# Local layers: inverse roots moved ahead of the residual's addition, value projection moved ahead of the second half of queries and keys

## The chip, the cores and the metric

One core of a Trainium2 chip runs the whole program. The metric is the device time of one execution in microseconds (us), the median of several runs. A profiled execution of the same program gives the rows that are read below.

## The reference, cut to what matters

The program computes two blocks. The first adds a gated delta rule and six local layers to a normalised input of 2 x 1024 rows of 128. The change touches only the six local layers:

```
for i in range(6):
    x = attn(shift_tokens(x)) + x          # 16 heads of 64, windows of 32 keys looking back one window
    x = ffn(shift_tokens(x)) + x           # layer norm, 128 -> 2*341, gelu gate, 341 -> 128
attn: q, k, v = x @ Wqkv
      q, k = l2norm(q)*qs, l2norm(k)*ks    # needs 1/sqrt of a sum of squares for each head
      q, k = rotary(q), rotary(k)
      out  = softmax(8 q k^T, masked) v;  return out @ Wo
```

Everything is float32. The second block (windowed attention and a mixture of columns) and the delta rule are unchanged.

## The kernel before

The local layers work on tiles of 128 rows: 16 tiles in a layer, 96 in all. They are software-pipelined: slot n issues the late parts of tile n-1, the scores and softmax of tile n, the turning (transposing) of queries and keys of tile n+1, and the projection, rotation and norms of tile n+2. There are slots from -3 to 101. Each engine has its own in-order list of what it does in a slot, written out by hand (TensorE from L1183, ScalarE from L1321, VectorE from L1519, GpSimd from L1601), and engines meet through semaphores.

A group of four tiles shares one feed-forward pass, spread over slots, so slots come in four kinds that repeat. I name them by what they add: the **narrow slot** (narrow L1162 and feed_back L1476 of one group, and group_in L1134 of the next), the **moments slot** (moments L1428 and normed L1464), the **norm slot** (turn_norm L1144 and the first gates), the **gates slot** (the other gates and linears, product L1468).

What an ordinary slot holds, engine by engine, before the change:

- TensorE: project(n+2, 1) into bank A[1], masks and scores(n) into S, turn_probs(n-1) into T[0] and T[1], project(n+2, 2), values(n-1) into O, turn_qk(n+1, 0) and (n+1, 1) into T, project(n+2, 3), turn_qk(n+1, 2) and (n+1, 3), project_v(n+1) into O, output(n-1) into T[0], project(n+3, 0). turn_qk(2) may begin when ScalarE has emptied T[0] of part 0; output (L1116) may begin when ScalarE has emptied T[0] of part 2; project_v (L1026) when O is emptied by keep_oT.
- ScalarE: square (L1241) of every projected quarter, keep_pT, exps(n), keep_oT(n-1), keep_qkT (L1265) for the four quarters, keep_v (L1279), and gelu with its table load. The third square stands between keep_qkT(1) and keep_qkT(2).
- VectorE: rope(n+2, j) for j = 0 to 3 (L1361: two products at L1371 and L1377 that read the projection from PSUM and a table from SBUF, and a sum of squares at L1381), soft_shift(n) (L1384: L1386, L1390), sums(n) (L1393: L1397 and the reciprocal L1399), add_back(n-1) (L1422: L1425, L1426, which wait for output), inverse_roots (L1401: eleven tiny steps on 128x36 in SBUF, L1414 to L1419, each waiting for the one before), normed (L1466), and product. After the roots it tells GpSimd (L1420).
- GpSimd: scale(n+1) (L1563, four products at L1570, waiting for the roots), keys_before, add_turned(n+2, j) (L1559, L1561), probs(n) (L1585, L1589: the exponentials times the reciprocals, both in SBUF), and in sixteen slots of the later layers a table product (L1595).
- SyncE: eight DMAs a slot that spread the values into windows (L980 to L986), after both halves of keep_v.

The order around the change, on VectorE:

```
if has(n): soft_shift(n)
if has(n + 2): rope(n + 2, 2)
if has(n): sums(n)
if has(n + 2): rope(n + 2, 3)
if has(n - 1): add_back(n - 1)
...
inverse_roots(n, n + 2)
```

Of the kernel before, what the change touches and what calls it, by code (L numbers as in the profile page):

```python
# [873 lines left out]
def local_layers(nc, x, h0, ident, identb, dram):  # L874

    with ExitStack() as ctx:
# [79 lines left out]
        def has(m):  # L956
            return 0 <= m < TILES
# [51 lines left out]
        def _(pe):  # L1009
# [16 lines left out]
            def project_v(m):  # L1026
                for e in range(2):
                    if m >= 2:
                        pe.wait_ge(oT_rdy, 2 * (m - 2) + e + 1)
                    elif m == 1:  # L1030
                        pe.wait_ge(v_rdy, e + 1)
                    pe.matmul(O[e][:], cols(m), w_of(m)[:, C_V + 512 * e:C_V + 512 * e + 512],  # L1032
                              start=True, stop=True).then_inc(v_done, 1)
# [69 lines left out]
            def turn_qk(m, c):  # L1103
                pe.wait_ge(qk_rdy, 4 * m + c + 1)
                if c < 2:
                    if m >= 2:
                        pe.wait_ge(pT_rdy, 2 * (m - 2) + c + 1)
                    elif m == 1:
                        pe.wait_ge(qkT_rdy, c + 3)
                else:  # L1110
                    pe.wait_ge(qkT_rdy, 4 * m + c - 1)
                for i in range(4):
                    last = pe.transpose(T[c % 2][:, P * i:P * i + P], qk[:, c, P * i:P * i + P], ident[:])  # L1113
                last.then_inc(qkT_done, 1)
# [68 lines left out]
            for n in range(FIRST_SLOT, LAST_SLOT + 1):  # L1183
                if group_at(n, 3) is not None:
                    k = group_at(n, 3)
                    pe.wait_ge(gl_rdy, 3 * k + 1)
                    gates(k, 2)
                    pe.wait_ge(gl_rdy, 3 * k + 2)
                    linears(k, 0)
                if has(n + 2):  # L1190
                    project(n + 2, 1)
                if has(n):
                    masks(n)
                if group_at(n, 4) is not None:
                    narrow(group_at(n, 4))
                if has(n):
                    scores(n, range(HP))
                if group_at(n, 2) is not None:
                    turn_norm(n, group_at(n, 2))
                if has(n - 1):  # L1200
                    turn_probs(n - 1, 0)
                    turn_probs(n - 1, 1)
                if has(n + 2):
                    project(n + 2, 2)
                if has(n - 1):
                    values(n - 1)
                if has(n + 1):
                    turn_qk(n + 1, 0)
                    turn_qk(n + 1, 1)
                if has(n + 2):  # L1210
                    project(n + 2, 3)
                if has(n + 1):
                    turn_qk(n + 1, 2)
                    turn_qk(n + 1, 3)
                    project_v(n + 1)
                if has(n - 1):
                    output(n - 1)
                if group_at(n, 0) is not None:
                    group_in(n, group_at(n, 0))
                if group_at(n, 2) is not None:  # L1220
                    k = group_at(n, 2)
                    pe.wait_ge(xnT_rdy, k + 1)
                    for i in range(2):
                        bank_free(n, i)
                        gates(k, i)
                if group_at(n, 3) is not None:
                    k = group_at(n, 3)
                    bank_free(n, 0)
                    bank_free(n, 1)
                    pe.wait_ge(u_rdy, 3 * k + 1)  # L1230
                    pe.wait_ge(gl_rdy, 3 * k + 3)
                    linears(k, 1)
                    linears(k, 2)
                if group_at(n, 4) is not None and group_at(n, 4) >= GROUPS - 4:
                    turn_back(n, group_at(n, 4))
                if has(n + 3):
                    project(n + 3, 0)

        @block.scalar
        def _(act):  # L1240
# [80 lines left out]
            for n in range(FIRST_SLOT, LAST_SLOT + 1):  # L1321
                if group_at(n, 3) is not None:
                    gelu(group_at(n, 3), 2)
                if has(n + 2):
                    square(n + 2, 1)
                if group_at(n, 2) is not None:
                    k = group_at(n, 2)
                    if k % 4 == 0 and k >= 8:
                        act.wait_ge(w_ld[(k // 4) % 2], w_need(k // 4))
                    keep_norm(k)  # L1330
                if has(n - 1):
                    keep_pT(n - 1, 0)
                    keep_pT(n - 1, 1)
                if has(n + 2):
                    square(n + 2, 2)
                if has(n):
                    exps(n)
                if has(n - 1):
                    keep_oT(n - 1)
                if has(n + 1):  # L1340
                    keep_qkT(n + 1, 0)
                    keep_qkT(n + 1, 1)
                if has(n + 2):
                    square(n + 2, 3)
                if has(n + 1):
                    keep_qkT(n + 1, 2)
                    keep_qkT(n + 1, 3)
                    keep_v(n + 1)
                if group_at(n, 0) is not None:
                    keep_x(group_at(n, 0))  # L1350
                if group_at(n, 2) is not None:
                    for i in range(2):
                        gelu(group_at(n, 2), i)
                if has(n + 3):
                    square(n + 3, 0)
                if group_at(n, 1) is not None:
                    normed(n, group_at(n, 1))

        @block.vector
        def _(dve):  # L1360
# [103 lines left out]
            def normed(n, k):  # L1464
                r = rn[n % 2][:, 2 * HEADS:]
                dve.scalar_tensor_tensor(shift[:], mv[:, :, 0], -1.0, r, ALU.mult, ALU.mult).then_inc(shift_rdy, 1)  # L1466
# [52 lines left out]
            for n in range(FIRST_SLOT, LAST_SLOT + 1):  # L1519
                if has(n + 2):  # L1520
                    rope(n + 2, 0)
                if group_at(n, 1) is not None:
                    edge_back(group_at(n, 1))
                    moments(n, group_at(n, 1))
                if group_at(n, 3) is not None:
                    product(group_at(n, 3), 0)
                if has(n + 2):
                    rope(n + 2, 1)
                if group_at(n, 4) is not None:
                    feed_back(group_at(n, 4))  # L1530
                if has(n):
                    soft_shift(n)
                if has(n + 2):
                    rope(n + 2, 2)
                if has(n):
                    sums(n)
                if has(n + 2):
                    rope(n + 2, 3)
                if has(n - 1):
                    add_back(n - 1)  # L1540
                if has(n + 2):
                    if group_at(n, 1) is not None:
                        dve.wait_ge(var_rdy, group_at(n, 1) + 1)
                    inverse_roots(n, n + 2)
                elif group_at(n, 1) is not None:
                    dve.wait_ge(var_rdy, group_at(n, 1) + 1)
                    lone_roots(group_at(n, 1))
                if group_at(n, 1) is not None:
                    normed(n, group_at(n, 1))
                if group_at(n, 3) is not None:  # L1550
                    product(group_at(n, 3), 1)
                    product(group_at(n, 3), 2)
                if group_at(n, 4) is not None and group_at(n, 4) >= GROUPS - 4:
                    result(group_at(n, 4))
# [3 lines left out]
        def _(pool):  # L1558
# [42 lines left out]
            for n in range(FIRST_SLOT, LAST_SLOT + 1):  # L1601
                if has(n + 1):
                    scale(n + 1)
                    if (n + 1) % 2 == 0:
                        keys_before(n + 1)
                if has(n + 2):
                    for j in range(3):
                        add_turned(n + 2, j)
                if has(n):
                    probs(n)  # L1610
                if has(n + 2):
                    add_turned(n + 2, 3)
                layer, t = n // NT + 1, n % NT
                if n >= NT and 2 <= t < 6 and layer < DEPTH:
                    table(layer, t - 2)
# [631 lines left out]
```

## Time and profile before

| what | us |
|---|---|
| median of 3 runs | 3628.23 |
| lowest, highest | 3626.58, 3634.66 |
| the profiled execution's own time | 3630.9 |
| its span, first to last instruction | 3629.1 |
| granted TensorE clock, mean | 0.882 |

The span has 94714 instructions. Busy over the span: TensorE 3050.2 us (84%), VectorE 2179.8 (60%), ScalarE 1501.6 (41%), GpSimd 1487.1 (41%). The local layers take the stretch from about 1058 to 2930 us. Read a busy share with care: the engines of this stage take turns in a chain, so an engine can set the pace without being busy all the time. A timeline row gives start, length, engine, line and operation, what it writes and reads, and in brackets how long the engine stood idle before it and what ended that.

### The profile page before, as it was taken

How to read it: one execution, taken by the hardware profiler on the slowest of the kernel's cores; microseconds unless marked ns; L12 is line 12 of the kernel's file. 1: busy time of each engine (PE TensorE's matmuls, PEld its weight loads, DVE VectorE, ACT ScalarE, POOL GpSimd, SP SyncE). 2: the span in 40 equal slices, each digit the busy share in tenths (PEclk: the TensorE clock that was granted, in tenths of full speed). 3: DMA queues.
4: the chain of work that ended last, by engine and by line, in shares of the span. 5: the costliest groups of instructions: out<-in, count | busy, mean ns of one | idle time of the engine just before them, and what ended most of it. 6: DMA issues, size and time to landing. Idle time of an engine off the chain costs nothing. (4 is left out here: it accounts for less than half of the span.)

```text
span 3629.1 us, 94714 instructions
## 1 busy us (share of the span) xinstructions
PE 3050.2 (84%) x39263; PEld 2180.7 (60%) x39263; DVE 2179.8 (60%) x4245; ACT 1501.6 (41%) x2550; POOL 1487.1 (41%) x1462
## 2 busy tenths in 40 slices
PE   4769999999758888888888888888888859888876
PEld 1158888888735555555555555555556625555544
DVE  6832222222138787778778888878887734656622
ACT  3522222222214555555555555555555523444420
POOL 0043333333226555655655665565555502222100
PEclk9977777777759999999999999999999978999975
DMA  0000000000021112212121221212111100000000
GB/s 26 0 6 0 0 0 0 0 0 0 14 86 53 41 40 58 65 46 57 53 59 44 57 70 42 57 53 60 41 46 44 42 22 1 0 0 0 0 9 12
DMA packets 60543, 109.42 MB, mean 30 GB/s; under 512 B 14467, under 2 KB 18581, under 8 KB 59301
## 3 DMA queue, kind: packets, MB, share of 16 engines
q1 hardware_dynamic: 59668, 103.40, 10.1%
q8 instruction: 260, 4.26, 0.5%
q10 hardware_dynamic: 528, 1.05, 0.1%
q14 instruction: 87, 0.70, 0.1%
HBM read 29.43 MB, written 1.05 MB: 8 GB/s over the span
## 5 line engine op out<-in xcount | busy, mean ns | idle before, releaser
L1561 POOL TENSOR_TENSOR l_rot_a<-l_rot_a,l_rot_b 128x512 f32<-128x512 f32 x384 | 484.9, 1271 | 247.1 <-DVE l_rot_b L1377 244.9
L1570 POOL TENSOR_TENSOR l_qk<-l_rot_a,l_rn 128x512 f32<-128x512 f32 x384 | 388.3, 1042 | 429.0 <-DVEq L1420 394.5
L1023 PE MATMUL l_A<-l_wts,l_H 128*128 128x512 f32 x768 | 393.5, 610 | 29.2 <-ACT l_H L1320 21.1
L1113 PE MATMUL l_T<-ident,l_qk 128*128 128x128 f32 x1536 | 230.5, 296 | 128.2 <-ACT l_qT L1277 125.7
L1246 ACT ACTIVATE l_sq<-l_A 128x512 f32<-128x512 f32 x384 | 231.2, 602 | 227.5 <-PE l_A L1023 227.5
L1371 DVE TENSOR_TENSOR l_rot_a<-l_A,l_tab 128x512 f32<-128x512 f32 x384 | 263.3, 686 | 90.7 <-ACT l_sq L1246 84.1
L1113 PEld LDWEIGHTS l_T<-ident,l_qk 128*128 128x128 f32 x1536 | 178.7, 150 | 214.1 <-issue 204.8
L1377 DVE TENSOR_TENSOR l_rot_b<-l_A,l_tab 128x512 f32<-128x512 f32 x384 | 261.0, 680 | 0.0
L1381 DVE TENSOR_REDUCE l_ss<-l_sq 128x8 f32<-128x512 f32 x384 | 259.1, 675 | 0.0
L1098 PEld LDWEIGHTS l_O<-l_pT,l_vw 64*64 64x64 f32 x9216 | 197.1, 138 | 94.8 <-ACT l_pT L1252 82.8
L1923 POOL TENSOR_TENSOR a_qz<-a_qT,a_heads 128x128 f32<-128x128 f32 x256 | 96.5, 399 | 357.4 <-PE a_s L1748 333.5
L1832 ACT ACTIVATE a_pr<-a_s,a_negmax 128x384 f32<-128x384 f32 x256 | 134.5, 576 | 229.6 <-DVE a_negmax L1875 229.6
L1875 DVE TENSOR_REDUCE a_negmax<-a_s 128x2 f32<-128x768 f32 x128 | 122.4, 956 | 172.1 <-PE a_s L1748 171.8
L664 DVE TENSOR_TENSOR c_kt_in<-c_kt_in,c_g 128x384 f32<-128x384 f32 x80 | 44.3, 554 | 302.0 <-PE c_g L561 302.0
L1123 PEld LDWEIGHTS l_T<-l_oT,l_wts 128*128 128x128 f32 x1536 | 191.8, 196 | 54.0 <-issue 51.3
L1098 PE MATMUL l_O<-l_pT,l_vw 64*64 64x32 f32 x9216 | 210.6, 223 | 13.0 <-issue 8.7
L1589 POOL TENSOR_TENSOR l_pn<-l_sd,l_rs 128x1024 f32<-128x1024 f32 x96 | 182.6, 1902 | 89.4 <-DVE l_rs L1399 89.4
L1032 PE MATMUL l_O<-l_wts,l_H 128*128 128x512 f32 x384 | 210.4, 676 | 0.0
L1098 PE MATMUL l_O<-l_pT,l_vn 64*64 64x32 f32 x3072 | 194.9, 221 | 2.5 <-issue 2.1
L1252 ACT ACTIVATE l_pT<-l_T 128x512 f32<-128x512 f32 x192 | 104.0, 594 | 222.8 <-PE l_T L1067 222.8
L1744 PE MATMUL a_s<-a_kT,a_qz 128*128 (+1 forms) x512 | 193.1, 500 | 0.4 <-ACT a_v L1818 0.4
L1023 PEld LDWEIGHTS l_A<-l_wts,l_H 128*128 128x128 f32 x768 | 130.1, 195 | 105.1 <-issue 80.4
(353 smaller groups left out, 6549.1 us busy)
## 6 DMA issues: line engine op xcount, KB each, us to landing
l_vw<-l_vn SPq DMA_DIRECT2D x384, 128.0 KB
l_vw<-l_vn SPq DMA_DIRECT2D x360, 64.0 KB
l_wts<-in_l_wts SPq DMA_DIRECT2D x18, 650.0 KB, 5.3
l_tab<-in_l_tables SPq DMA_DIRECT2D x6, 1024.0 KB, 5.1
l_wts<-in_l_wts SPq DMA_DIRECT2D x6, 635.5 KB, 4.4
a_mask<-in_a_mask SPq DMA_DIRECT2D x1, 1024.0 KB
result<-x SPq DMA_DIRECT2D x1, 1024.0 KB, 5.1
d_w_qkv<-in_d_w_qkv SPq DMA_DIRECT2D x1, 864.0 KB, 4.4
```

Of the source, the lines that this page charges most:

```text
L1023: pe.matmul(A[j % 2][:], cols(m), w_of(m)[:, C_QKV + 512 * j:C_QKV + 512 * j + 512], start=True, stop=True).then_inc(pq_done, 1)
L1032: pe.matmul(O[e][:], cols(m), w_of(m)[:, C_V + 512 * e:C_V + 512 * e + 512], start=True, stop=True).then_inc(v_done, 1)
L1098: last = pe.matmul(O[bank][DH * half:DH * half + DH, P * i + WIN * wd:P * i + WIN * wd + WIN], keys, pT[r, pair, WIN * wd:WIN * wd + WIN], ...
L1113: last = pe.transpose(T[c % 2][:, P * i:P * i + P], qk[:, c, P * i:P * i + P], ident[:])
L1123: last = pe.matmul(T[0][:, 0:P], w_of(m)[:, C_WO + D * pair:C_WO + D * pair + D], oT[:, pair, :], start=(pair == 0), stop=(pair == HP - 1))
L1246: act.activation(sq[:, j % 2, :], A[j % 2][:], ACT.Square).then_inc(sq_rdy, 1)
L1371: dve.tensor_tensor(rot_a[p][:, j, :].rearrange("p (a d) -> p a d", d=DH), src.rearrange("p (a d) -> p a d", d=DH), table[:, a, t:t + 1, : ...
L1377: dve.tensor_tensor(rot_b[:, j, :].rearrange("p (a e d) -> p a e d", a=8, e=2), swapped, sins.to_broadcast([P, 8, 2, DH // 2]), ALU.mult). ...
L1381: dve.tensor_reduce(ss[p][:, 8 * j:8 * j + 8], sq[:, j % 2, :].rearrange("p (a d) -> p a d", d=DH), AX, ALU.add).then_inc(ss_rdy, 1)
L1561: pool.tensor_tensor(rot_a[m % 2][:, j, :], rot_a[m % 2][:, j, :], rot_b[:, j, :], ALU.add).then_inc(rot_rdy, 1)
L1570: pool.tensor_tensor(qk[:, j, :].rearrange("p (a d) -> p a d", d=DH), rot_a[p][:, j, :].rearrange("p (a d) -> p a d", d=DH), rn[p][:, 8 * ...
L1744: pe.matmul(s_ps[p % 2][:, e, 0:SPAN], qz[:, 2 * p + e, :], kT[:, bass.ds(t * P, SPAN)], start=True, stop=False, skip_group_check=True)
```

## The change

Four moves, no instruction added or removed.

- TensorE issues project_v(n+1) ahead of turn_qk(n+1, 2) and (n+1, 3) instead of behind them; ScalarE accordingly runs keep_v(n+1) ahead of keep_qkT(n+1, 2) and (n+1, 3).
- VectorE runs rope(n+2, 3) ahead of sums(n) instead of behind it.
- VectorE runs inverse_roots and normed ahead of add_back(n-1) instead of behind it.
- GpSimd runs add_turned(n+2, 3) ahead of probs(n) instead of behind it.

```diff
--- before.py
+++ after.py
@@ -1210,9 +1210,9 @@
                 if has(n + 2):
                     project(n + 2, 3)
                 if has(n + 1):
+                    project_v(n + 1)
                     turn_qk(n + 1, 2)
                     turn_qk(n + 1, 3)
-                    project_v(n + 1)
                 if has(n - 1):
                     output(n - 1)
                 if group_at(n, 0) is not None:
@@ -1343,9 +1343,9 @@
                 if has(n + 2):
                     square(n + 2, 3)
                 if has(n + 1):
+                    keep_v(n + 1)
                     keep_qkT(n + 1, 2)
                     keep_qkT(n + 1, 3)
-                    keep_v(n + 1)
                 if group_at(n, 0) is not None:
                     keep_x(group_at(n, 0))
                 if group_at(n, 2) is not None:
@@ -1532,12 +1532,10 @@
                     soft_shift(n)
                 if has(n + 2):
                     rope(n + 2, 2)
+                if has(n + 2):
+                    rope(n + 2, 3)
                 if has(n):
                     sums(n)
-                if has(n + 2):
-                    rope(n + 2, 3)
-                if has(n - 1):
-                    add_back(n - 1)
                 if has(n + 2):
                     if group_at(n, 1) is not None:
                         dve.wait_ge(var_rdy, group_at(n, 1) + 1)
@@ -1547,6 +1545,8 @@
                     lone_roots(group_at(n, 1))
                 if group_at(n, 1) is not None:
                     normed(n, group_at(n, 1))
+                if has(n - 1):
+                    add_back(n - 1)
                 if group_at(n, 3) is not None:
                     product(group_at(n, 3), 1)
                     product(group_at(n, 3), 2)
@@ -1604,12 +1604,10 @@
                     if (n + 1) % 2 == 0:
                         keys_before(n + 1)
                 if has(n + 2):
-                    for j in range(3):
+                    for j in range(4):
                         add_turned(n + 2, j)
                 if has(n):
                     probs(n)
-                if has(n + 2):
-                    add_turned(n + 2, 3)
                 layer, t = n // NT + 1, n % NT
                 if n >= NT and 2 <= t < 6 and layer < DEPTH:
                     table(layer, t - 2)
```

## Rows read from the trace of the kernel before

**Rows 1.** Windows: start:end, length, busy of each engine (instructions), PEclk, DMA share, GB/s

```profile
1058.00:2930.00 1872.00, 1632.82 (x30364) 1085.07 (x30365) 1483.92 (x3160) 998.35 (x1696) 1087.63 (x931) 0.96 0.18 51
```

**Rows 2.** Waits in the local layers: engine, what, who ended it: total us, times, longest

```profile
DVE l_H L1425 <- PE l_T L1123: 239.5, 96, 8.6
...
PE l_T L1113 <- ACT l_qT L1277: 125.7, 65, 4.3
```

**Rows 3.** Timeline of VectorE: the end of a moments slot, then a norm slot

```profile
1898.54 0.69 DVE L1371 TENSOR_TENSOR l_rot_a<-l_A,l_tab 128x512 f32<-128x512 f32 x1 [0.35 <-ACT l_sq L1246]
...
1904.05 0.28 DVE L1425 TENSOR_TENSOR l_H<-l_T,l_H 64x128 f32<-64x128 f32 x1 [3.62 <-PE l_T L1123]
...
1907.31 1.05 DVE L1466 SCALAR_TENSOR_TENSOR l_shift<-l_mv,l_rn 128x4 f32<-128x4 f32 x1
1908.39 0.69 DVE L1371 TENSOR_TENSOR l_rot_a<-l_A,l_tab 128x512 f32<-128x512 f32 x1
...
1910.55 0.69 DVE L1371 TENSOR_TENSOR l_rot_a<-l_A,l_tab 128x512 f32<-128x512 f32 x1 [0.28 <-ACT l_sq L1246]
...
1914.74 0.68 DVE L1371 TENSOR_TENSOR l_rot_a<-l_A,l_tab 128x512 f32<-128x512 f32 x1
...
1916.53 1.21 DVE L1397 TENSOR_REDUCE l_rs<-l_sd 128x16 f32<-128x1024 f32 x1
1917.77 0.25 DVE L1399 RECIPROCAL l_rs<-l_rs 128x16 f32<-128x16 f32 x1
1918.38 0.69 DVE L1371 TENSOR_TENSOR l_rot_a<-l_A,l_tab 128x512 f32<-128x512 f32 x1 [0.36 <-ACT l_sq L1246]
...
1922.17 0.28 DVE L1425 TENSOR_TENSOR l_H<-l_T,l_H 64x128 f32<-64x128 f32 x1 [1.91 <-PE l_T L1123]
...
1922.80 0.18 DVE L1414 TENSOR_SCALAR l_ss<-l_ss 128x36 f32<-128x36 f32 x1
...
1925.09 0.20 DVE L1419 SCALAR_TENSOR_TENSOR l_rn<-l_rn_t,l_rn 128x36 f32<-128x36 f32 x1
1925.50 0.69 DVE L1371 TENSOR_TENSOR l_rot_a<-l_A,l_tab 128x512 f32<-128x512 f32 x1 [0.21 <-ACT l_sq L1246]
```

**Rows 4.** Timeline of ScalarE: the same slot, and the exponential of the next

```profile
1914.86 1.06 ACT L1256 ACTIVATE l_sd<-l_sd 128x1024 f32<-128x1024 f32 x1 [1.74 <-DVE l_sd L1390]
...
1917.73 0.62 ACT L1246 ACTIVATE l_sq<-l_A 128x512 f32<-128x512 f32 x1
...
1932.96 1.06 ACT L1256 ACTIVATE l_sd<-l_sd 128x1024 f32<-128x1024 f32 x1
```

**Rows 5.** Timeline of TensorE, the same slot: values and output

```profile
1918.47 1.88 PE L1032 MATMUL l_O<-l_wts,l_H 128*128 128x512 f32 x4
1920.19 1.95 PE L1123 MATMUL l_T<-l_oT,l_wts 128*128 128x128 f32 x16
```

**Rows 6.** Timeline of GpSimd, the same slot, and the scale ahead of it

```profile
1907.30 4.04 POOL L1570 TENSOR_TENSOR l_qk<-l_rot_a,l_rn 128x512 f32<-128x512 f32 x4 [5.90 <-DVEq L1420]
...
1918.10 1.90 POOL L1589 TENSOR_TENSOR l_pn<-l_sd,l_rs 128x1024 f32<-128x1024 f32 x1 [0.74 <-DVE l_rs L1399]
```

**Rows 7.** Timeline of GpSimd, an early slot where the roots met it

```profile
1101.13 1.26 POOL L1561 TENSOR_TENSOR l_rot_a<-l_rot_a,l_rot_b 128x512 f32<-128x512 f32 x1
```

**Rows 8.** Timeline of VectorE, the same moment

```profile
1101.03 0.18 DVE L1414 TENSOR_SCALAR l_ss<-l_ss 128x36 f32<-128x36 f32 x1
1101.24 1.20 DVE L1415 SCALAR_TENSOR_TENSOR l_rn<-l_ss,l_magic 128x36 int32<-128x36 int32 x1
```

**Rows 9.** One line, VectorE L1415: count, duration ns min/median/max, first and last start

```profile
L1415 DVE SCALAR_TENSOR_TENSOR l_rn<-l_ss,l_magic x96: 195/196/1200, 1075.7 to 2884.3; 128x36 int32<-128x36 int32 x96
```

**Rows 10.** The same of GpSimd L1595

```profile
L1595 POOL TENSOR_TENSOR l_tab<-l_tab,l_scales x24: 1260/1264/1277, 1048.5 to 2420.8; 128x512 f32<-128x512 f32 x24
```

**Rows 11.** Timeline of VectorE, a moments slot

```profile
1966.39 0.85 DVE L1438 TENSOR_SCALAR l_ss<-l_mv 128x4 f32<-128x4 f32 x1
```

**Rows 12.** Timeline of VectorE, a gates slot: the subtraction ahead of the exponential

```profile
1931.01 1.23 DVE L1390 TENSOR_TENSOR l_sd<-l_S,l_mx 128x1024 f32<-128x1024 f32 x1
```

## The prediction

> **What bounds the kernel now.** I read the windows first. In the local layers TensorE is busy 1632.82 of 1872 us and VectorE 1483.92 [rows 1]; neither is full, so the pace may be set by a chain that passes between them. The waits say where. VectorE waits before each of the 96 additions to the residual (L1425), 239.5 us in all, and TensorE waits 125.7 us for the turned queries to leave T[0] [rows 2].
>
> The timelines turn this into a loop. Call X the start of rope 3. In the norm slot X is 1918.38. It had to wait for the third square, and the sums' reciprocal had ended at 1918.02 [rows 3, 4]. Output begins at 1920.19 [rows 5], the addition at 1922.17 after an idle 1.91 us, the roots at 1922.80, and the next tile's rope 0 at 1925.50 [rows 3]. So X to the next rope 0 is 7.12 us, 3.79 of it to the addition. The other half, rope 0 (1908.39) to X, is 9.99 us: ropes 0 and 1, the two softmax steps, then on ScalarE the exponential (1914.86) and its copies up to the square at 1917.73 [rows 3, 4]. A closed ring, VectorE, ScalarE, TensorE, VectorE, paces a slot. The end of the moments slot differs: X 1898.54, addition 1904.05, rope 0 at 1908.39 [rows 3], 9.85 us.
>
> **The ring after the change, part by part.** All four moves leave instruction counts and DMAs alone, so I only ask what is late next.
>
> - *Values ahead of the second half.* Before, value products start at 1918.47 and output 1.72 us later [rows 5]. After, they fill the time in which TensorE waits for T[0]. But output now needs T[0] of quarter 2, whose copy stands behind two value copies on ScalarE. By the same lengths the output starts about X + 1.6 instead of X + 1.8, with an idle of some 0.5 us ahead of it. SyncE's spreading DMAs start about a microsecond earlier and are needed a slot later: nothing.
> - *Roots ahead of the addition.* The addition's wait of 1.91 us vanishes in the ring: it would come last, when the output is long done. This alone saves.
> - *Rope 3 ahead of the sums.* Before, the sums (1916.53 to 1918.02, 1.49 us with the reciprocal) filled the time until the square [rows 3]. After, they come behind X. A rope takes 1.79 us (1914.74 to 1916.53 [rows 3]), so the reciprocal ends at R = X + 1.79 + 1.49 = X + 3.28.
> - *GpSimd.* The weights (L1589) started 0.08 us after the reciprocal and took 1.90 us [rows 3, 6]. Before, the roots came 4.7 us after that start (1922.80). After, they start together with it.
>
> The last point decides. Both the roots and the weights read two operands from SBUF. Rows show what happens when such a pair meets. At 1101.13 GpSimd began an addition of 1.26 us; the root step at 1101.24 took 1.20 us, though its median is 0.196, and ended at 1102.44, 0.05 us behind GpSimd's 1102.39 [rows 7 to 9]. The same is seen each period at 1907.31: 1.05 us for a 128x4 operation that began with the first 1.04 us scaling product [rows 3, 6]. The first root step, 0.18 us, may get in ahead of it; the second waits. The price of the meeting per slot is bounded below by nothing (VectorE gets through) and above by the full 1.90 plus that step's 0.14; I take R + 1.98 for the weights' end, R + 2.03 for the second step's end, since both met pairs behaved so.
>
> The Trainium skill, "SBUF — State Buffer", section "SBUF: two separate sides", says that the port pair which VectorE and GpSimd share is an exclusive lock that the first comer keeps for its whole instruction; by that rule GpSimd too would wait for the first root step, and 96 x 0.14 = 13 us would be added to my sum.
>
> Eleven root steps last 2.49 us (1922.80 to 1925.29 [rows 3]), 0.23 a step. Behind the second, nine remain: 9 x 0.23 = 2.07, end at R + 4.10. About 0.2 us later comes the addition, 0.63 us (1922.17 to 1922.80), and rope 0 starts at R + 4.93 = X + 8.21. That is 8.21 - 7.12 = **+1.09 us** in each of three slots of a period. In the moments slot, normed adds 1.08 (1907.31 to 1908.39) before the addition: X + 9.29 instead of 9.85, **-0.56**.
>
> Three gains elsewhere in the ring. The addition between roots and rope 0 moves the moments' last step 0.6 us later against GpSimd's scaling; that step took 0.85 us beside it [rows 11], and would now come as the scaling ends: **-0.60**. In the gates slot the exponential started at 1932.96 though its input ended at 32.24 [rows 4, 12]; ScalarE was loading a table, which a slower ring covers: **-0.67**. In the norm slot the wait of 0.28 at rope 1 goes [rows 3]: **-0.28**.
>
> Sum of a period: 3 x 1.09 - 0.56 - 0.60 - 0.67 - 0.28 = +1.16 us. With 24 groups some 23 periods run at full pace: +27 us. The period shown holds 3.62 + 3 x 1.91 = 9.35 us of waits for the addition, 24 of them 224, while the row has 239.5 [rows 2, 3]; part of the extra 15 us is in full slots and is saved too, I take 5: +22. Sixteen table products of GpSimd, 1.26 us each [rows 10], now follow the weights directly and meet the roots again: +20. Together **+42 us** on the profiled execution's 3630.9, 3672.9; it stands 2.7 us above the median 3628.23, so 3670.
>
> TensorE and GpSimd don't reach the ring. The value products need the copy that precedes the turned queries, and scores are needed a slot later. TensorE waits in turn_probs until add_back is done, in the moments slot about 1 us, but the square that sets X comes 4 us later than its projection by these lengths. The weights end at R + 2, the next use on TensorE is over 5 us on.
>
> **The rivals.**
>
> 1. *VectorE isn't held.* The roots, if not stopped, end at R + 2.53 and rope 0 starts at X + 6.64: -0.48 in three slots, 6.64 + 1.08 - 9.85 = -2.13 in the fourth, -0.60 and -0.28 as above, the table load stays. -4.45 x 23 = -102 us, and no table cost: 3526. For it speaks that I never see the weights themselves meet the roots; against it, both kinds of meeting seen. 0.13.
> 2. *Held for less.* At 1101.03 a first step ran in 0.18 us while the weights' record still had 0.14 us to go, and steps might slip in between weights and table. Then 96 x 0.14 = 13 us and the 20 us of the tables go: 3637. 0.11.
> 3. *T[0] joins the ring.* If keep_v in front of the key copies delays output past X + 7.4, when the roots end, its 0.55 us come on top: 96 x 0.55 = 53, 3723. By my sum output ends near X + 3.6, far from it. 0.05.
> 4. *The ring isn't the bound and the relief of TensorE's waits counts*, 125.7 us at most, less 50 for the new wait at output: 3552. The constant 3.79 and 1.91 speak against it. 0.03.
>
> **How the numbers follow.** Forecast 0.68: 3670, and by its own bounds (0.2 us a slot either way over 96) 3650 to 3690. The range goes to rivals 2 and 3 at a distance, 3625 to 3705, and leaves rivals 1, 4 and most of 3 out, near 2 in 10. A measurement of this kernel can tell some 0.2%, 7 us. Faster by more: rivals 1 and 4 and a little, 0.17. Within: part of rival 2, 0.07. Slower: the rest, 0.76.
>
> **What would show it.** In the changed profile L1415 should take about 1.9 us in nearly every slot instead of 0.196, and end with L1589; L1417 should take some 1.4 us in sixteen slots. VectorE's wait before L1425 should be near zero, the wait before rope 3 some 1.8 us, ended by the square. TensorE's wait at L1113 should shrink and one at L1123 appear. X to rope 0 should be 8.2 us. A median of L1415 near 0.2, or a wait left at L1425, makes the forecast wrong.

## The result, and the profile after

The changed kernel takes 3675.91 us (median of 4 runs, 3671.05 to 3678.74) beside 3627.40 for the kernel before. The ratio is 1.0135, with a 95% interval of 1.0119 to 1.0151: slower by 1.35%. The profiled execution spans 3675.2 us, 46.1 more than before.

The page of the changed kernel begins with span and busy time:

```profile
span 3675.2 us, 94714 instructions
...
PE 3075.2 (84%) x39263; PEld 2181.5 (59%) x39263; DVE 2328.8 (63%) x4245; ACT 1490.5 (41%) x2550; POOL 1493.8 (41%) x1462
```

The work is the same, yet VectorE is busy 2328.8 us instead of 2179.8: 149 us that no instruction was added for. That alone points to instructions that last longer. The waits of the local layers (engine, what waited, who ended it: total us, times, longest), to be set beside [rows 2]:

```profile
DVE l_rot_a L1371 <- ACT l_sq L1246: 199.0, 97, 20.6
...
PE l_O L1032 <- ACT l_oT L1263: 70.7, 29, 3.4
...
PE l_O L1165 <- DVE l_u L1473: 46.2, 23, 3.0
PE l_T L1123 <- ACT l_kT L1277: 44.0, 88, 0.7
...
DVE l_H L1425 <- PE l_T L1123: 11.6, 3, 8.6
```

The wait for the output is gone (239.5 us before, 11.6 now). In its place VectorE waits 199.0 us for the square ahead of rope 3, where the sums used to lie. In the kernel before that row was:

```profile
DVE l_rot_a L1371 <- ACT l_sq L1246: 84.1, 141, 20.4
```

Now VectorE from one rope 3 to the next rope 0, in the moments slot; [rows 3] are the same operations of before:

```profile
1922.62 0.69 DVE L1371 TENSOR_TENSOR l_rot_a<-l_A,l_tab 128x512 f32<-128x512 f32 x1 [1.77 <-ACT l_sq L1246]
...
1924.42 1.21 DVE L1397 TENSOR_REDUCE l_rs<-l_sd 128x16 f32<-128x1024 f32 x1
1925.67 0.25 DVE L1399 RECIPROCAL l_rs<-l_rs 128x16 f32<-128x16 f32 x1
1925.84 0.12 DVE L1414 TENSOR_SCALAR l_ss<-l_ss 128x36 f32<-128x36 f32 x1
1925.99 0.20 DVE L1415 SCALAR_TENSOR_TENSOR l_rn<-l_ss,l_magic 128x36 int32<-128x36 int32 x1
1926.23 1.78 DVE L1417 TENSOR_TENSOR l_rn_t<-l_rn 128x36 f32<-128x36 f32 x1
1928.04 0.20 DVE L1418 TENSOR_TENSOR l_rn_t<-l_rn_t,l_ss 128x36 f32<-128x36 f32 x1
...
1929.65 0.20 DVE L1419 SCALAR_TENSOR_TENSOR l_rn<-l_rn_t,l_rn 128x36 f32<-128x36 f32 x1
1930.00 1.05 DVE L1466 SCALAR_TENSOR_TENSOR l_shift<-l_mv,l_rn 128x4 f32<-128x4 f32 x1
1930.98 0.28 DVE L1425 TENSOR_TENSOR l_H<-l_T,l_H 64x128 f32<-64x128 f32 x1
...
1931.59 0.69 DVE L1371 TENSOR_TENSOR l_rot_a<-l_A,l_tab 128x512 f32<-128x512 f32 x1
```

and GpSimd beside it:

```profile
1923.99 1.28 POOL L1561 TENSOR_TENSOR l_rot_a<-l_rot_a,l_rot_b 128x512 f32<-128x512 f32 x1 [2.38 <-DVE l_rot_b L1377]
1926.00 1.95 POOL L1589 TENSOR_TENSOR l_pn<-l_sd,l_rs 128x1024 f32<-128x1024 f32 x1 [0.73 <-DVE l_rs L1399]
1929.99 4.05 POOL L1570 TENSOR_TENSOR l_qk<-l_rot_a,l_rn 128x512 f32<-128x512 f32 x4 [2.04 <-DVEq L1420]
```

Read them together. The reciprocal ends at 1925.92. Two root steps pass, the third (L1417, 1926.23) lasts 1.78 us and ends at 1928.01, just behind the weights, which end at 1927.95. Then the steps run at 0.23 us again. X to rope 0 is 8.97 us here, and 7.99 in a plain slot:

```profile
1941.21 0.69 DVE L1371 TENSOR_TENSOR l_rot_a<-l_A,l_tab 128x512 f32<-128x512 f32 x1 [1.77 <-ACT l_sq L1246]
...
1949.20 0.69 DVE L1371 TENSOR_TENSOR l_rot_a<-l_A,l_tab 128x512 f32<-128x512 f32 x1
```

How often that happens stands in the rows of the single lines (count, ns min/median/max, first and last start). L1417 and L1418 run three times a slot, so a median says little and the maximum much; over all 96 slots, 92 have one L1417 of 1.78 us, and 16 have an L1418 of 1.19 us, each ending with one of the sixteen table products (counted from the trace, an operation longer than its minimum by 0.1 us or more):

```profile
L1415 DVE SCALAR_TENSOR_TENSOR l_rn<-l_ss,l_magic x96: 195/197/199, 1075.3 to 2933.2; 128x36 int32<-128x36 int32 x96
...
L1417 DVE TENSOR_TENSOR l_rn_t<-l_rn x288: 195/197/1785, 1075.6 to 2936.4; 128x36 f32<-128x36 f32 x144
...
L1418 DVE TENSOR_TENSOR l_rn_t<-l_rn_t,l_ss x288: 195/196/1201, 1075.8 to 2936.6; 128x36 f32<-128x36 f32 x144
```

In the kernel before no L1417 was stopped:

```profile
L1417 DVE TENSOR_TENSOR l_rn_t<-l_rn x288: 195/196/199, 1075.9 to 2885.9; 128x36 f32<-128x36 f32 x144
```

Not everything on VectorE is stopped. The sums (L1397, 1924.42) run beside GpSimd's addition in 1.21 us, as in [rows 3], and rope 0 at 1931.59 runs beside the scaling in 0.69 us. Over the whole changed kernel L1397 takes 1.21 to 1.22 us and L1371 0.67 to 0.69.

I paired every start of rope 3 with the next start of rope 0 for slots 5 to 89 in both traces. The mean lengths, in us:

| slot | rope 0 to X, before | after | X to rope 0, before | after |
|---|---|---|---|---|
| narrow | 11.35 | 12.11 | 7.22 | 8.20 |
| moments | 11.71 | 11.75 | 10.02 | 9.15 |
| norm | 10.13 | 9.69 | 7.11 | 8.20 |
| gates | 11.04 | 10.48 | 8.49 | 9.53 |

The period grows from 77.07 to 79.11 us. Nearly 23 periods of 2.04 us are the 46 us. These are mean lengths, and they hold the sixteen table stops; where I compare a plain slot with the forecast below, I take 7.99 us, the median.

### The profile page after: what moved, and what is told of

It reads as the page before. It is cut to its first block and busy times, and to the rows that moved or that the text cites. A ratio compares the mean times of both kernels' runs of the same rounds, so it can differ in the third digit from the quotient of the medians.

```text
span 3675.2 us, 94714 instructions
## 1 busy us (share of the span) xinstructions
PE 3075.2 (84%) x39263; PEld 2181.5 (59%) x39263; DVE 2328.8 (63%) x4245; ACT 1490.5 (41%) x2550; POOL 1493.8 (41%) x1462
## 3 DMA queue, kind: packets, MB, share of 16 engines
q10 hardware_dynamic: 528, 1.05, 0.1%
HBM read 29.43 MB, written 1.05 MB: 8 GB/s over the span
## 5 line engine op out<-in xcount | busy, mean ns | idle before, releaser
L1371 DVE TENSOR_TENSOR l_rot_a<-l_A,l_tab 128x512 f32<-128x512 f32 x384 | 263.1, 685 | 201.9 <-ACT l_sq L1246 199.0
L1123 PE MATMUL l_T<-l_oT,l_wts 128*128 128x128 f32 x1536 | 196.4, 281 | 46.5 <-ACT l_kT L1277 44.0
L1113 PEld LDWEIGHTS l_T<-ident,l_qk 128*128 128x128 f32 x1536 | 183.0, 147 | 70.9 <-issue 66.4
L1589 POOL TENSOR_TENSOR l_pn<-l_sd,l_rs 128x1024 f32<-128x1024 f32 x96 | 187.1, 1949 | 82.9 <-DVE l_rs L1399 82.9
L1123 PEld LDWEIGHTS l_T<-l_oT,l_wts 128*128 128x128 f32 x1536 | 180.9, 193 | 66.7 <-issue 64.0
L1113 PE MATMUL l_T<-ident,l_qk 128*128 128x128 f32 x1536 | 215.2, 285 | 3.1 <-ACT l_qT L1277 1.7
L1098 PE MATMUL l_O<-l_pT,l_vw 64*64 64x32 f32 x9216 | 206.2, 221 | 11.2 <-issue 6.8
L1417 DVE TENSOR_TENSOR l_rn_t<-l_rn 128x36 f32<-128x36 f32 x288 | 202.2, 702 | 9.8
```

What stands on the lines that cost most here:

```text
L1098: last = pe.matmul(O[bank][DH * half:DH * half + DH, P * i + WIN * wd:P * i + WIN * wd + WIN], keys, pT[r, pair, WIN * wd:WIN * wd + WIN], ...
L1123: last = pe.matmul(T[0][:, 0:P], w_of(m)[:, C_WO + D * pair:C_WO + D * pair + D], oT[:, pair, :], start=(pair == 0), stop=(pair == HP - 1))
L1371: dve.tensor_tensor(rot_a[p][:, j, :].rearrange("p (a d) -> p a d", d=DH), src.rearrange("p (a d) -> p a d", d=DH), table[:, a, t:t + 1, : ...
L1417: step(dve.tensor_tensor(t, y, y, ALU.mult), 3 * i + 3)
```

## The experiments

Each kernel ran beside the kernel before on the same chip; ratios are to that kernel. Those built on the changed kernel should be compared with its 1.0135.

**weights_held.** The changed kernel; GpSimd waits until the roots are done:

```diff
                 if has(n):
+                    if has(n + 2):
+                        pool.wait_ge(rn_rdy, n + 3)
                     probs(n)
```

> The changed kernel, but GpSimd's weights (L1589) wait until the roots are done, so the two never run together. My theory, that the meeting of roots and weights at SBUF sets the loss: the long root step (1.78 us) falls to 0.2, X to the next rope 0 falls from 8.0 to about 6.4 us, the table products no longer stop a step, and normed now meets the weights instead of the scaling (up to 1.9 us instead of 1.05). 4 x 1.6 - 0.85 = 5.5 us a period, 23 periods, and 16 us for the tables: about 3676 - 142 = 3534, up to 3560 if TensorE takes over somewhere. Rival, that the loss is the order itself (the sums now stand behind rope 3, exposed): no change, 3676, as nothing of VectorE's order moves.

Measured: 3542.68 us, ratio 0.9763 (0.9730 to 0.9795). One wait added to GpSimd takes off 3.7% of the time. The lines of roots and normed:

```profile
L1417 DVE TENSOR_TENSOR l_rn_t<-l_rn x288: 195/196/199, 1071.3 to 2794.1; 128x36 f32<-128x36 f32 x144
...
L1466 DVE SCALAR_TENSOR_TENSOR l_shift<-l_mv,l_rn x24: 163/1910/1914, 1197.2 to 2844.5; 128x4 f32<-128x4 f32 x24
```

Of all root steps only two are longer than 0.2 us (0.76 us each, at L1414), and normed, which now starts beside the weights, takes 1.91 us instead of 1.05. X to rope 0 is 6.40 us in the narrow slot (median). VectorE's order wasn't touched, so the order by itself isn't the loss against the kernel before; the meeting is. By mean lengths the period falls from 79.11 to 73.33 us, and 5.6 of these 5.8 us come off X to rope 0.

**sums_back.** The changed kernel with two of its moves undone:

```diff
+                if has(n):
+                    sums(n)
                 if has(n + 2):
                     rope(n + 2, 3)
-                if has(n):
-                    sums(n)
...
-                    for j in range(4):
+                    for j in range(3):
                         add_turned(n + 2, j)
                 if has(n):
                     probs(n)
+                if has(n + 2):
+                    add_turned(n + 2, 3)
```

> The changed kernel with the sums again ahead of rope 3 on VectorE and the weights again ahead of the last addition on GpSimd; roots ahead of the residual and values first are kept. My theory: the weights end about X + 1.6, so only GpSimd's last addition (1.27 us, to X + 2.9) meets the roots, which start at X + 1.8: one root step of about 1.1 us, X to rope 0 about 6.1 us (before 7.12, after 8.0). Some 6 us a period less than before: about 3500, range 3480 to 3545. Rival, that the roots ahead of the residual are what costs: stays above 3627.

Measured: 3500.07 us, ratio 0.9653 (0.9615 to 0.9691).

```profile
L1414 DVE TENSOR_SCALAR l_ss<-l_ss x96: 183/882/912, 1069.7 to 2750.6; 128x36 f32<-128x36 f32 x96
```

Now it is the first root step that is stopped, for 0.88 us instead of 0.18, by the end of GpSimd's last addition (in the trace it ends 0.04 us behind it). X to rope 0 is 6.07 us in the narrow slot by the median. I had put the stopped step at about 1.1 us. L1414 reads and writes one SBUF tensor only (each of the other ten steps has two inputs), and it is stopped all the same.

**swap_alone.** The kernel before with only those two moves made (the diff above, reversed, on the kernel before).

> The kernel before with only two moves: rope 3 ahead of the sums, last addition ahead of the weights. The residual still comes ahead of the roots. My theory: roots start at X + 4.4 and are stopped by the rest of the weights, to X + 5.3: a step of about 0.8 us in three slots of four, X to rope 0 about 7.95, +58 us, tables +17, table load of ScalarE covered -14: about 3688. Rival, that the sums' exposure itself costs its 1.49 us in each slot: +143, 3770. Rival, that these two moves are harmless: 3627.

Measured: 3682.55 us, ratio 1.0143 (1.0108 to 1.0177).

```profile
L1414 DVE TENSOR_SCALAR l_ss<-l_ss x96: 119/898/944, 1074.7 to 2936.8; 128x36 f32<-128x36 f32 x96
```

A stop of 0.7 us in three slots of four, X to rope 0 7.83 by the median in the narrow slot where I had 7.95. So the swap alone is as slow as the whole change, and on top of it the roots' and the values' moves together bring nothing that can be told apart: 1.0143 without them, 1.0135 with them. The traces say why. In a plain slot of the kernel before, VectorE stands idle 1.91 us ahead of the addition. With the swap the sums fill most of that time, and 0.49 us of idle time is left:

```profile
1946.44 0.28 DVE L1425 TENSOR_TENSOR l_H<-l_T,l_H 64x128 f32<-64x128 f32 x1 [0.49 <-PE l_T L1123]
```

So in a plain slot the roots' move has only 0.49 us left to save, and it costs more than that: behind the addition the roots meet the tail of the weights (0.72 us longer than normal), ahead of it they meet nearly all of them (1.58). The moments slot, where 2.5 us of idle time is left with the swap and hardly a root step is stopped (L1414 takes 0.26 us by the mean), gains by the move instead.

**values_alone.** The kernel before with TensorE's and ScalarE's move:

```diff
+                    project_v(n + 1)
                     turn_qk(n + 1, 2)
                     turn_qk(n + 1, 3)
-                    project_v(n + 1)
...
+                    keep_v(n + 1)
                     keep_qkT(n + 1, 2)
                     keep_qkT(n + 1, 3)
-                    keep_v(n + 1)
```

> The kernel before with only TensorE's and ScalarE's move: values projected and copied ahead of the second half of queries and keys. My theory: TensorE's wait of 125.7 us at L1113 nearly vanishes, a wait of 40 to 50 us for T[0] appears at L1123, output starts about 0.2 us earlier against X and 0.5 in the moments slot, so the ring gains 1.2 us a period: about 3600. Rival, that the T[0] wait eats it all: 3627, or slower by up to 0.5 us a slot, 3675.

Measured: 3618.16 us, ratio 0.9959 (0.9941 to 0.9977): 0.4% faster, less than the 0.8% I gave it.

```profile
DVE l_H L1425 <- PE l_T L1123: 220.2, 96, 9.3
...
PE l_O L1032 <- ACT l_oT L1263: 69.7, 28, 3.3
...
PE l_T L1123 <- ACT l_kT L1277: 39.5, 87, 0.7
```

The wait at L1113 is gone from the list, one of 69.7 us ahead of the values and one of 39.5 us for T[0] came. The addition starts 4.0 us behind X in the narrow and norm slots (3.8 to 3.9 before) and 4.5 in the moments slot (5.7 before), mean values. I had the sign wrong for the narrow and norm slots: output starts 1.95 and 1.97 us behind X there, where it started 1.88 and 1.81 us behind it. I put that down to the new wait for the copy out of T[0]; no run separates it. Only in the gates slot does output start 0.1 us earlier.

**roots_alone.** The kernel before with only the roots moved:

```diff
-                if has(n - 1):
-                    add_back(n - 1)
...
                     inverse_roots(n, n + 2)
...
                     normed(n, group_at(n, 1))
+                if has(n - 1):
+                    add_back(n - 1)
```

> The kernel before with one move: roots and normed ahead of the residual's addition. Sums ahead of rope 3, weights ahead of the last addition, values behind the keys, as before. My theory: GpSimd's last addition, to X + 2.9, stops the first root step, roots end about X + 5.1, and output, done at X + 3.8, is no longer waited for: X to rope 0 about 6.1 us, 6.9 in the moments slot, as in sums_back. What sums_back had beyond this is the values' move, which is off the ring now: 3500 to 3515. Rival, that the values' move is needed for the gain (TensorE's 126 us at L1113 are then the bound): 3560 or more.

Measured: 3506.97 us, ratio 0.9648 (0.9631 to 0.9666), the same as sums_back within the intervals. TensorE still waits 104.1 us at L1113:

```profile
PE l_T L1113 <- ACT l_qT L1277: 104.1, 70, 3.9
```

So losing it isn't needed for the gain. VectorE isn't free of what stands behind output, though: rope 0 of the norm slot stands idle 0.89 us on average for the square of project(n+3, 0) (0.75 in sums_back).

**add_held.** sums_back, and GpSimd's last addition waits for the roots too:

```diff
                     probs(n)
                 if has(n + 2):
+                    pool.wait_ge(rn_rdy, n + 3)
                     add_turned(n + 2, 3)
```

> sums_back, and GpSimd's last addition also waits until the roots are done, so that nothing of GpSimd meets the roots. My theory: X to rope 0 falls from 6.1 to about 5.2 us; normed meets that addition (1.27 us) instead of a scaling product (1.05). 3 x 0.85 + 0.6 = 3.2 us a period, -70 us, if VectorE's ring still is the bound: 3430. TensorE is busy 67 of the 71.6 us of a period by then, so it may take over: up to 3480. Rival, that the holding only shifts the loss to the scaling and the queries: no change, 3500.

Measured: 3470.03 us, ratio 0.9544 (0.9525 to 0.9564), the fastest of all.

```profile
L1414 DVE TENSOR_SCALAR l_ss<-l_ss x96: 182/183/186, 1074.7 to 2721.2; 128x36 f32<-128x36 f32 x96
```

No root step is stopped. But X to rope 0 did not fall to 5.2 us; its medians are 6.2 to 6.9. VectorE in one slot:

```profile
1806.15 0.69 DVE L1371 TENSOR_TENSOR l_rot_a<-l_A,l_tab 128x512 f32<-128x512 f32 x1 [0.35 <-ACT l_sq L1246]
...
1808.14 0.18 DVE L1414 TENSOR_SCALAR l_ss<-l_ss 128x36 f32<-128x36 f32 x1
...
1810.77 0.28 DVE L1425 TENSOR_TENSOR l_H<-l_T,l_H 64x128 f32<-64x128 f32 x1
...
1811.96 0.69 DVE L1371 TENSOR_TENSOR l_rot_a<-l_A,l_tab 128x512 f32<-128x512 f32 x1 [0.59 <-ACT l_sq L1246]
```

Rope 0 stands idle 0.59 us ahead of its start, for a square of ScalarE, and with it for project(n+3, 0), which TensorE issues behind output. So the ring now goes through TensorE and ScalarE again: X to rope 0 is 5.81 us here, and 6.85 in the norm slot (median). That is why some 30 to 40 us came of the 70 that I had forecast; the bound of 3480 for this case held.

One comparison more: in add_held and in weights_held hardly a root step is stopped, but add_held has the sums ahead of rope 3, as in the kernel before. It is 2.2% faster (0.9544 against 0.9763). So the exposed sums cost something too: by mean lengths X to rope 0 is 0.2 to 0.8 us shorter in the three slots without normed. In the moments slot it is 1.8 us shorter, 0.6 of them because normed takes 1.28 us beside the last addition and 1.91 beside the weights.

**held_values_back.** add_held with the values' move undone.

> add_held with the values again behind the second half of queries and keys, as in the kernel before. In add_held rope 0 no longer waits for roots or addition in most slots but for the square of project(n+3, 0), which TensorE issues behind output. If the values' move delays output against X (4.03 us to the addition where the kernel before has 3.79), undoing it brings the square 0.2 us earlier in three slots, but the wait at L1113 returns, nearly 4 us in the moments slot. My theory: the moments slot decides, 1 us a period lost against 0.6 gained: 3470 + 10 = 3480. Rival: the values' move is a loss in this version: 3455.

Measured: 3481.31 us, ratio 0.9594 (0.9563 to 0.9624). The intervals just overlap; the values' move is worth about 0.5% here, at the edge of what can be told. The time came out as I had forecast, the split didn't: by mean lengths of X to rope 0 the moments slot loses 0.33 us and not 1, the norm slot 0.13, and only the narrow slot gains (0.34).

**weights_halved.** The changed kernel with the weights as two operations:

```diff
-                pool.tensor_tensor(pn[:].rearrange("p a e k -> p e a k"), sd[m % 2][:].rearrange("p (e a) k -> p e a k", e=2),
...
-                                   ALU.mult).then_inc(p_rdy, 1)
+                for e in range(2):
+                    last = pool.tensor_tensor(pn[:].rearrange("p a e k -> p e a k")[:, e:e + 1],
...
+                                              ALU.mult)
+                last.then_inc(p_rdy, 1)
```

> The changed kernel with the weights as two GpSimd operations of half the columns, about 1 us each. If whichever holds SBUF keeps it for one whole instruction, root steps are stopped twice for some 0.8 us, by the first half and by the second, with one step let through between them: about the same total, 3676 (up to 16 us less if more steps pass). Rival, that a root step is merely slowed while GpSimd runs, in proportion: every root step in those 2 us is longer by the same factor, none is stopped for 0.8.

Measured: 3670.72 us, ratio 1.0110 (1.0083 to 1.0137), not told apart from the changed kernel. VectorE, then GpSimd (two operations merged in one row):

```profile
1940.76 0.20 DVE L1415 SCALAR_TENSOR_TENSOR l_rn<-l_ss,l_magic 128x36 int32<-128x36 int32 x1
1940.99 0.92 DVE L1417 TENSOR_TENSOR l_rn_t<-l_rn 128x36 f32<-128x36 f32 x1
1941.95 0.97 DVE L1418 TENSOR_TENSOR l_rn_t<-l_rn_t,l_ss 128x36 f32<-128x36 f32 x1
1942.95 0.20 DVE L1419 SCALAR_TENSOR_TENSOR l_rn<-l_rn_t,l_rn 128x36 f32<-128x36 f32 x1
```

```profile
1940.77 2.09 POOL L1590 TENSOR_TENSOR l_pn<-l_sd,l_rs 128x512 f32<-128x512 f32 x2 [0.74 <-DVE l_rs L1399]
```

Two root steps are stopped, 0.92 and 0.97 us, and the next ones take 0.20. A slowdown in proportion would have stretched all of them. One root step was let through between GpSimd's two halves, and the next was stopped again; it is so in 92 of 96 slots.

**product_first.** The changed kernel with the gates slot's two products ahead of the addition:

```diff
-                if has(n - 1):
-                    add_back(n - 1)
                 if group_at(n, 3) is not None:
                     product(group_at(n, 3), 1)
                     product(group_at(n, 3), 2)
+                if has(n - 1):
+                    add_back(n - 1)
```

> The changed kernel with the two products of the gates slot ahead of the residual's addition. For the miss in the narrow slot, which grew by 0.8 us where I forecast nothing: if narrow starts late because the products stand behind roots and addition, it now starts 0.6 us earlier, the wait before L1494 (9.2 us) goes, and the ring gains 0.3 to 0.7 us a period: 3660 to 3669. Rival, that the narrow slot grew by TensorE's low clock alone: 3676, and narrow still takes 4.5 us in some groups.

Measured: 3668.62 us, ratio 1.0092 (1.0074 to 1.0110), 0.4% under the changed kernel, intervals apart. The narrow slot's rope 0 to X is 11.66 us on average instead of 12.11. Why, shows in the changed kernel. TensorE before, then TensorE in the changed kernel, then VectorE, then windows (start:end, length, busy of each engine, PEclk, DMA share, GB/s):

```profile
1945.12 2.84 PE L1165 MATMUL l_O<-l_u,l_wts 128*128 128x512 f32 x6 [0.99 <-DVE l_u L1473]
```

```profile
1968.93 4.54 PE L1165 MATMUL l_O<-l_u,l_wts 128*128 128x512 f32 x6 [1.98 <-DVE l_u L1473]
```

```profile
1973.51 0.74 DVE L1494 SCALAR_TENSOR_TENSOR l_H<-l_O,l_wts,l_H 64x512 f32<-64x512 f32 x1 [1.06 <-PE l_O L1165]
```

```profile
1968.90:1971.50 2.60, 2.57 (x3) 1.11 (x4) 2.60 (x5) 0.00 (x0) 2.60 (x4) 0.52 0.00 0
...
1965.00:1968.90 3.90, 1.95 (x6) 0.58 (x4) 3.47 (x13) 1.20 (x2) 2.06 (x3) 1.00 0.45 119
```

TensorE stands idle 1.98 us until the products are there, the granted clock goes from 1.00 to about half (1.2 of 2.4 GHz) and narrow takes 4.54 us where it takes 2.84 at full clock. VectorE's feed-back, on the ring, waits 1.06 us for it. In the changed kernel 13 of 24 narrows are that slow (over 4 us), in the kernel before none, with product_first 3.

The idle time alone costs the ring nothing. Of the slots 9 to 89 of the changed kernel, narrow ran at full clock in nine, and rope 0 to X of these is 11.2 to 11.6 us, as in most slots of the kernel before, with up to 1.98 us of idle time ahead of narrow; in the twelve where it was slow it is 12.4 to 13.8. With product_first the idle time is 1.47 us by the median, and VectorE's wait before L1494 falls from 9.2 us in all to 1.1. So half a microsecond less of idle time went with full clock in ten more narrows.

## Why the prediction was right, and where it missed

The direction, the main mechanism and the total held: 3670 forecast, 3675.9 measured, inside the range of 3625 to 3705. Several steps of the sum did not. Step by step:

- **The ring** was the right thing to read. The five kernels that shorten it (weights_held, sums_back, roots_alone, add_held, held_values_back) are faster by 2.4 to 4.6%, and TensorE's 126 us at L1113 turned out to be worth little: in roots_alone 104 us of it remain, and the kernel is as fast as sums_back.
- **The meeting of roots and weights** is shown by weights_held: 3.7% goes with one wait. The Trainium skill's rule ("SBUF — State Buffer", section "SBUF: two separate sides") that the first comer keeps the shared pair for a whole instruction fits weights_halved's 0.92 and 0.97 us. By its other half GpSimd would wait for a first root step too, for which I had put +13 us. The root step that began 0.01 us ahead of the weights took 0.20 us, and the weights' mean rose only from 1902 to 1949 ns: 0.05 us a slot, 5 us, came of that. Here the measurement decides.
- **Which step is stopped** was wrong. I said the second, to R + 2.03; it was the third, and the second had begun 0.01 us ahead of the weights. I had also written that a median of L1415 near 0.2 us would make the forecast wrong. It is 0.197: by my own sign the forecast fails, though the meeting took place one step later. The sign was tied to one line where it should have been tied to the chain of eleven. One step more got through, so X to rope 0 is 7.99 instead of 8.21 in a plain slot and 8.97 instead of 9.29 in the moments slot.
- **The tables** were sized 20 us; sixteen stops of 1.0 us beyond the normal length are 16, on L1418 and not on L1417.
- **The moments' last step** missed. I forecast -0.60 in each. In every second moments slot it is: 0.33 us instead of 0.88. In the others (one operation more stands in front, edge_back) the step took 0.58 us before; now it starts after the scaling and meets GpSimd's next addition: 1.25 us. Rope 0 to X stayed at 11.75 on average instead of falling to 11.11.

```profile
L1438 DVE TENSOR_SCALAR l_ss<-l_mv x24: 170/426/1256, 1198.3 to 2982.5; 128x4 f32<-128x4 f32 x24
```

- **The narrow slot** missed. I wrote that TensorE doesn't reach the ring. It does there, and rope 0 to X grew by 0.76 us: late products, idle TensorE, half clock in 13 of 24, late feed-back (product_first gave back 0.45). Over 23 periods that is 17 of the 46 us, a term that I had put at nothing.
- **Table load of ScalarE and the wait at rope 1**: forecast -0.67 and -0.28; rope 0 to X fell by 0.56 us in the gates slot and by 0.44 in the norm slot.
- **The values' move** in the changed kernel is off the ring, as forecast; my claim that output then starts earlier against X was wrong in sign for the narrow and norm slots (values_alone).

So the total came out near by luck, by errors that partly cancel: 0.22 us a slot too much for the stop, some 20 us in all, against 0.76 + 0.64 us a period too little in two slots, some 32 us. Forecast for a period without the tables were +1.0 us, measured 2.04 - 16/23 = +1.3.

Left open: the second root step passes where it starts 0.01 us ahead of the weights, and normed is stopped where it starts 0.01 us behind the scaling. Both fit that the first comer wins, but the distance between the two was never varied on purpose.

## What to carry to other kernels

Where VectorE and GpSimd stop each other, as here (1.78 us for a step of 0.20), the order in which each gives its semaphore matters as much as what waits for what. Look for chains of small operations on VectorE that read SBUF alone, and see that no long GpSimd operation is released by the instruction just ahead of them. One wait added to GpSimd (weights_held) took 3.7% off the changed kernel, about as much as the best single reordering took off the kernel before (3.5%, roots_alone). And parts of a change don't add up when they meet in one place: -0.4%, +1.4% and -3.5% alone made +1.35% together. A summed forecast can be near by luck: mine hid misses of opposite sign.

## What I had not expected of the hardware

- The first root step (L1414) takes 0.12 us where it follows the reciprocal directly (changed kernel, weights_held) and 0.18 behind the addition or a rope (kernel before, add_held). Behind the reciprocal its record starts 0.08 us before the reciprocal's ends.
- TensorE's granted clock fell to half with idle times of 1.9 to 3.0 us ahead of 13 of 24 narrows of the changed kernel, though the same idle time of 1.98 us left it at full speed in three others.
